# Scaled values on GpSimd, the keys' second half projected last, GpSimd's norms dealt out over the pairs

### Which function is being tuned?

```python
q, k, v = heads(ln(ln(x)) @ Wq), *heads(ln(ctx) @ Wkv)      # 16 heads of 64
attn = softmax(clip(q @ k.T * 64 ** -0.5, -11.0, 11.0))
x = x + (attn @ v) @ Wo + bo
h = ln(x)
top_vals, top_idx = top_k(h @ Wg, 2)                        # 8 experts
comb = (one_hot(top_idx) * softmax(top_vals)).sum() * alpha
x = x + sum_e(comb[e] * (gelu(ln_e(h) @ fc1[e] + b1[e]) @ fc2[e] + b2[e]))
```

### What does the change do?

The scaling of the values moves from VectorE to GpSimd, with a semaphore `vals_scaled` that `values` waits for. The last three chunks of a pair change order: the values' halves go to slots 5 and 6 and the keys' second half to slot 7; `chunk_no` counts chunks in that order. GpSimd's program goes pair by pair: first the scaling for the next pair, then the roots and norms that the pair is given. The norm of the next latents on ScalarE moves from units 0 to 3 of the pair m == 1 to units 4 to 7.

```diff
@@ -427,7 +427,7 @@
     ctx_stats_done, ctx_moments, ctx_root_done = sem("ctx_stats_done"), sem("ctx_moments"), sem("ctx_root_done")
     lat_normed, ctx_normed = sem("lat_normed"), sem("ctx_normed")
     turned, affine_done, hi_copied, split_done = sem("turned"), sem("affine_done"), sem("hi_copied"), sem("split_done")
-    proj_ready, proj_hi, proj_split = sem("proj_ready"), sem("proj_hi"), sem("proj_split")
+    proj_ready, proj_hi, proj_split, vals_scaled = sem("proj_ready"), sem("proj_hi"), sem("proj_split"), sem("vals_scaled")
     scores_ready, exp_done, clip_done, hi_done, lo_done = (
         sem("scores_ready"), sem("exp_done"), sem("clip_done"), sem("hi_done"), sem("lo_done"))
     pv_done, o_rec_done, attn_done = sem("pv_done"), sem("o_rec_done"), sem("attn_done")
@@ -444,7 +444,12 @@
 
     UNITS_ALL, PAIRS = B * KI * UNITS, B * KI
     LAST = B - 1
-    CHUNK_AT = {0: 0, 2: 1, 5: 2, 6: 3, 7: 4}
+    CHUNK_AT = {0: 0, 2: 1, 5: 3, 6: 4, 7: 2}
+
+    def chunk_no(pair, c):
+
+        return pair * CHUNKS + 1 + (c if pair == 0 else list(CHUNK_AT.values()).index(c))
+
     TURN_AT = {(2, 3): 0, (2, 4): 1, (4, 4): 2, (5, 4): 3, (6, 4): 4, (7, 3): 5}
     OUT_TAIL = 2
     SCATTER_AT = 7
@@ -506,7 +511,7 @@
 
         kind, *at = item
         if kind == "proj":
-            return proj_split, at[0] * CHUNKS + at[1] + 1
+            return proj_split, chunk_no(*at)
         if kind == "attn":
             return at_lo, at[0] + 1
         if kind == "turn":
@@ -657,10 +662,16 @@
         def centred(out, src, mean, root):
             return pool.tensor_scalar(out, src, mean, root, ALU.subtract, ALU.mult)
 
-        def context_norm(b):
+        def context_norm(b, tokens):
             pool.wait_ge(ctx_root_done, b + 1)
-            for t in range(ST):
+            for t in tokens:
                 centred(ctx_in[:, t, :], ctx_in[:, t, :], ctx_mean_var[:, t, 0:1], ctx_root[:, t:t + 1]).then_inc(ctx_normed, 1)
+
+        def scaled_values(pair):
+            for half in range(2):
+                pool.wait_ge(proj_hi, chunk_no(pair, 3 + half))
+                v, v_s = (a[:, pair % 2, half * 4:half * 4 + 4, :, 0:DH].rearrange("p t h d -> p (t h) d") for a in (vals, vals_s))
+                pool.tensor_scalar(v_s, v, 1 / LO_SCALE, None, ALU.mult).then_inc(vals_scaled, 1)
 
         def gate_norm(b):
             pool.wait_ge(g_root_done, b + 1)
@@ -674,20 +685,27 @@
 
         latents_root(0)
         context_root(0)
+        scaled_values(0)
         for b in range(B):
-            if b < LAST:
-                latents_root(b + 1)
-            if b > 0:
-                gate_root(b - 1)
-                gate_norm(b - 1)
-            if b < LAST:
-                context_root(b + 1)
-                context_norm(b + 1)
-            if b > 0:
-                twice_norm(b - 1)
-            if b > 0:
-                for i in range(2 * NT):
-                    scatter(b - 1, i // 2, i % 2)
+            for m in range(KI):
+                pair = b * KI + m
+                if pair + 1 < PAIRS:
+                    scaled_values(pair + 1)
+                if m == 0 and b < LAST:
+                    latents_root(b + 1)
+                if m == 1 and b > 0:
+                    gate_root(b - 1)
+                    gate_norm(b - 1)
+                if m == 2 and b < LAST:
+                    context_root(b + 1)
+                    context_norm(b + 1, range(6))
+                if m == 3 and b < LAST:
+                    context_norm(b + 1, range(6, ST))
+                if m == 3 and b > 0:
+                    twice_norm(b - 1)
+                if b > 0 and m == step("rows", b)[0]:
+                    for i in range(2 * NT):
+                        scatter(b - 1, i // 2, i % 2)
         pool.wait_ge(acc_cleared, 16)
         pool.wait_ge(acc_set, LAST * 16)
         for t in range(TILES):
@@ -729,7 +747,7 @@
             ins.then_inc(affine_done, 1)
 
         def proj_hi_part(pair, c):
-            act.wait_ge(proj_ready, pair * CHUNKS + c + 1)
+            act.wait_ge(proj_ready, chunk_no(pair, c))
             src, parity = ps[:, bank_of("proj", pair, c)], pair % 2
             if c == 0:
                 act.activation(qrys[:, parity, 0], src, ACT.Copy, scale=1 / W_SCALE).then_inc(proj_hi, 1)
@@ -832,9 +850,9 @@
                     if u == 2:
                         act.wait_ge(wo_loaded, 16)
                         act.activation(wo_hi[:], wo_in, ACT.Copy, scale=W_SCALE).then_inc(w_hi_done, 1)
-                    if b < LAST and m == 1 and j < NT:
-                        latent_norm(b + 1, j)
-                        latent_norm(b + 1, j + 1)
+                    if b < LAST and m == 1 and j >= NT:
+                        latent_norm(b + 1, j - NT)
+                        latent_norm(b + 1, j - NT + 1)
         X.gelu(act, 0, 0)
         act.wait_ge(pv_done, UNITS_ALL)
         for t in range(TILES):
@@ -909,7 +927,7 @@
             dve.tensor_tensor(lo_, whole, hi_, ALU.subtract).then_inc(split_done, 1)
 
         def proj_lo_part(pair, c):
-            dve.wait_ge(proj_hi, pair * CHUNKS + c + 1)
+            dve.wait_ge(proj_hi, chunk_no(pair, c))
             src, parity = ps[:, bank_of("proj", pair, c)], pair % 2
             if c == 0:
                 lo_of(qrys[:, parity, 1], src, qrys[:, parity, 0], 1 / W_SCALE).then_inc(proj_split, 1)
@@ -918,9 +936,7 @@
                 lo_of(keys_lo[:, parity, t], src, keys_hi[:, parity, t], 1 / W_SCALE).then_inc(proj_split, 1)
             else:
                 t = slice((c - 3) * 4, (c - 2) * 4)
-                v, v_s, v_lo = (a[:, parity, t, :, 0:DH].rearrange("p t h d -> p (t h) d")
-                                for a in (vals, vals_s, vals_lo))
-                dve.tensor_scalar(v_s, v, 1 / LO_SCALE, None, ALU.mult)
+                v, v_lo = (a[:, parity, t, :, 0:DH].rearrange("p t h d -> p (t h) d") for a in (vals, vals_lo))
                 lo_of(v_lo, src.rearrange("p (t d) -> p t d", d=DH), v, 1 / W_SCALE).then_inc(proj_split, 1)
 
         def clip(u):
@@ -1365,7 +1381,7 @@
                     pe.wait_ge(split_done, b * 6 + 2)
                 if c == 1:
                     pe.wait_ge(split_done, b * 6 + 4)
-                if c == 2:
+                if c in (2, 4):
                     pe.wait_ge(split_done, b * 6 + 6)
             if pair == 0 and c in (0, 1, 3):
                 pe.wait_ge(w_lo_done, (1, 2, 0, 3)[c])
@@ -1378,9 +1394,9 @@
             pair, st = divmod(u, UNITS)
             parity = pair % 2
             if st == 0:
-                pe.wait_ge(proj_split, pair * CHUNKS + 2)
+                pe.wait_ge(proj_split, chunk_no(pair, 1))
             if st == 4:
-                pe.wait_ge(proj_split, pair * CHUNKS + 3)
+                pe.wait_ge(proj_split, chunk_no(pair, 2))
             if u >= 2:
                 pe.wait_ge(exp_done, u - 1)
             t = slice(st * P, (st + 1) * P)
@@ -1395,12 +1411,14 @@
         def values(u):
             pair, st = divmod(u, UNITS)
             parity, slot = pair % 2, u % P_RING
+            if st % 4 == 0:
+                pe.wait_ge(vals_scaled, 2 * pair + st // 4 + 1)
             if st == 0:
-                pe.wait_ge(proj_split, pair * CHUNKS + 4)
+                pe.wait_ge(proj_split, chunk_no(pair, 3))
                 if pair > 0:
                     pe.wait_ge(attn_done, pair)
             if st == 4:
-                pe.wait_ge(proj_split, pair * CHUNKS + 5)
+                pe.wait_ge(proj_split, chunk_no(pair, 4))
             pe.wait_ge(lo_done, u + 1)
             for h in range(2):
                 for n in range(NT):
```

### What did one profiled run look like?

One profiled execution on the slowest core, in us unless ns is written; L12 is line 12 of the kernel. 1 busy time (PEld: TensorE's weight loads), 2 busy tenths in 40 slices (PEclk: granted clock), 3 DMA queues, 4 the chain that ended last, 5 costly groups with the idle time before them and its releaser, 6 DMA issues.

```text
span 1006.3 us, 32782 instructions
## 1 busy us (share of the span) xinstructions
PE 922.5 (92%) x13118; PEld 655.1 (65%) x13118; DVE 892.5 (89%) x1618; ACT 806.9 (80%) x1279; POOL 265.2 (26%) x211
## 2 busy tenths in 40 slices
PE   3889999999899999989999999999778988999995
PEld 2456667677567767656776766766566756777773
DVE  6999999999999999999999999999969999666663
ACT  5888898888889898888989888887768877666662
POOL 3024300002780003278000408003004352223222
PEclk9999999999999999999999999999989999999998
DMA  7700000170000027000002400001484473322221
GB/s 278 201 2 2 3 2 2 46 193 23 2 2 2 2 65 218 23 2 2 3 2 72 149 23 2 2 3 45 162 297 106 106 212 71 49 45 49 46 43 22
DMA packets 51457, 64.95 MB, mean 65 GB/s; under 512 B 3392, under 2 KB 47312, under 8 KB 51184
## 3 DMA queue, kind: packets, MB, share of 16 engines
q1 hardware_dynamic: 43648, 53.07, 17.0%
q0 software_dynamic: 7232, 9.60, 5.6%
q10 hardware_dynamic: 432, 0.19, 0.1%
HBM read 33.80 MB, written 29.05 MB: 62 GB/s over the span
## 4 chain that ended last, share of the span: by engine, by line
DVE 48%; PE 20%; DMA 11%; ACT 10%; issue 8%; SPq 1%; POOL 1%; DVEq 0%; POOLq 0%; ACTq 0%
DVE space L934 16%; DMA out<-xf 9%; DVE space L929 8%; DVE w L869 6%; ACT space L757 4%; PE ps L1391 4%; PE ps L1349 3%; PE ps L1454 2%; ACT space L750 2%; PE ps L1355 2%; DVE space L942 2%; PE ps L1408 2%; PE ps L1412 1%; PE ps L1410 1%; DVE xf L263 1%
## 5 line engine op out<-in xcount | busy, mean ns | idle before, releaser
L934 DVE SCALAR_TENSOR_TENSOR space<-space 128x1024 f16<-128x1024 f16 x256 | 311.7, 1220 | 13.1 <-ACT space L757 12.5
L757 ACT ACTIVATE space<-space 128x1024 f16<-128x1024 f32 x256 | 268.0, 1056 | 67.3 <-DVE space L929 66.8
L750 ACT ACTIVATE space<-ps 128x1024 f32<-128x1024 f32 x256 | 247.7, 1024 | 13.6 <-PE ps L1391 13.4
L1408 PE MATMUL ps<-w,space 128*128 128x65 f16 x2048 | 212.7, 195 | 23.3 <-DVE space L934 16.6
L1408 PEld LDWEIGHTS ps<-w,space 128*128 128x128 f16 x2048 | 188.6, 98 | 50.3 <-issue 26.0
L1410 PE MATMUL ps<-w,space 128*128 128x64 f16 x2048 | 212.5, 193 | 0.0
L1412 PE MATMUL ps<-spare,space 128*128 128x65 f16 x2048 | 212.2, 194 | 0.0
L1410 PEld LDWEIGHTS ps<-w,space 128*128 128x128 f16 x2048 | 187.6, 99 | 10.0
L1391 PE MATMUL ps<-w 64*128 64x512 f16 x1536 | 188.0, 378 | 0.0
L1412 PEld LDWEIGHTS ps<-spare,space 128*128 128x128 f16 x2048 | 187.7, 97 | 0.0
L929 DVE TENSOR_SCALAR space<-space 128x1024 f32<-128x1024 f32 x256 | 167.9, 692 | 4.2 <-ACT space L750 3.3
(11 more groups left out here) (217 smaller groups left out, 1560.5 us busy)
## 6 DMA issues: line engine op xcount, KB each, us to landing
rows_by_expert<-blank SPq DMA_DIRECT2D x32, 530.0 KB, 10.9
w_even<-in_L_ffn_fc_w SPq DMA_DIRECT2D x12, 512.0 KB, 5.6
w_odd<-in_L_ffn_fc_w SPq DMA_DIRECT2D x12, 512.0 KB, 7.3
xf<-rows_by_expert SPq DMA_DIRECT2D x39, 132.5 KB, 2.1
w_even<-in_ctx SPq DMA_DIRECT2D x4, 1024.0 KB, 6.1
space<-in_L_ffn_fc_w SPq DMA_DIRECT2D x8, 512.0 KB, 7.7
x<-in_x SPq DMA_DIRECT2D x4, 512.0 KB, 6.8
space<-in_L_xattn_Wkv SPq DMA_DIRECT2D x2, 1024.0 KB, 13.9
```

The source lines that it names most:

```text
L750: act.activation(expo[:, u % E_RING], ps[:, bank:bank + 2, :].rearrange("p a b -> p (a b)"), ACT.Exp, scale=DH ** -0.5, bias=math.log(LO_S ...
L757: act.activation(p_hi[:, u % P_RING], expo[:, u % E_RING], ACT.Copy, scale=1 / LO_SCALE).then_inc(hi_done, 1)
L934: dve.scalar_tensor_tensor(out=p_lo[:, u % P_RING], in0=p_hi[:, u % P_RING], scalar=-LO_SCALE, in1=expo[:, u % E_RING], op0=ALU.mult, op1= ...
L1408: pe.matmul(o_ps(h, n, OW), p_hi[:, slot, w], vals[:, parity, st, h, 0:OW], start=st == 0 and n == 0, stop=False, skip_group_check=True)
```

### How long did it take before?

| | before |
|---|---|
| median of 3 runs | 1007.83 us (1007.4 to 1009.74) |
| the profiled execution | 1008.02 us, span 1006.3 us |
| PE busy | 922.5 us (92%) |
| DVE busy | 892.5 us (89%) |
| ACT busy | 806.9 us (80%) |
| POOL busy | 265.2 us (26%) |
| chain that ended last, by engine | DVE 48%, PE 20%, DMA 11%, ACT 10%, issue 8% |

### What was predicted before the run?

VectorE was taken to pace the attention loop, TensorE close behind. Near 15 us of relief, half counted as lost to TensorE, left about 7.5 us; likeliest 1000.5 us, 8 times in 10 between 994 and 1010 us.

### What happened to the run time?

Faster: a run takes 0.55% less time than it did.

| | before | after |
|---|---|---|
| median | 1009.74 us (5 runs, 1007.4 to 1012.1) | 1003.86 us (5 runs, 1002.23 to 1005.11) |
| ratio of the times | | 0.9945, 95% interval 0.9929 to 0.996 |
| profiled execution | 1008.02 us, span 1006.3 us | 1005.11 us, span 1003.3 us |

The account below looks back on a forecast made before the run.

Parts of the forecast that it names:

- 64 scalings cost about 15 us of VectorE: Attention loop, VectorE: dropping two scalings per pair, 64 x 0.20 us plus about 2, frees near 15 us.
- VectorE's other operations keep their lengths beside a busy GpSimd: Attention loop, VectorE: its remaining operations get no longer; the projection split takes 0.68 us in both places.
- TensorE becomes the bound, so half is lost: Attention loop: TensorE, with only 0.4 points more slack, bounds part of the time; about 7.5 us counted.
- GpSimd needs 4.1 us for 512 f16 elements: GpSimd's scaling of the values: about 4.1 us each by length, 8.3 us per pair of 21.0, slack 4 us.
- The slow path to 1030 us: GpSimd's f16 scaling takes 8 us instead of 4, every pair's values wait; slower by over 0.3% given 0.17.
- The new order costs nothing: End of each pair: the keys' second half, now last, is wanted only with the next pair's fifth unit; no cost.

### Why was the prediction right, and where its steps were not?

The forecast was 1000.5 us, 7.3 us faster; the kernel took 1003.86 us, 5.5 us faster by the ratio. The total came out near, in part by luck: a price was left out (VectorE's clips became longer), a gain was left out (the dealt-out norms), and the loss expected from TensorE was larger than the idle time that the change brought.

**Main cause.** VectorE paces most of the attention loop before the change (54% of the loop's part of the chain that ended last, TensorE 25%), and it gave up 64 scalings. Over the loop of 31 pairs, 14.3 us of its time went to them, each counted from its start to the start of the next operation. In the same count its clips took 5.9 us more, its low parts 1.6 us more, and idle time 0.7 us more; what is left is, within 0.1 us, the loop's gain of 6.2 us. The clips' part is GpSimd's scaling: with the scaling left out on both engines, 5.6 us of clips are gone again. Of the low parts' 1.6 us, 0.6 go with it. With the scaling put back on VectorE and the rest of the change kept, the kernel took 1006.86 us: moving the scaling is worth 3.0 us, and the other parts of the change 2.4 us by the ratio. The start of the loop came 0.6 us later.

**"64 scalings cost about 15 us of VectorE"** held: 14.3 us in the loop. With the scaling simply left out of the kernel before, it took 1001.85 us, about 8 us less. So even relief without a price on VectorE would not have brought 15.

**"VectorE's other operations keep their lengths beside a busy GpSimd"** failed, and it was the largest miss. It was read from the low part of a projection, which reads PSUM; that one stays at 0.68 us in every run. The clip, f32 in SBUF, does not: 16 of the 19 that start while the scaling runs take about 1.09 us instead of 0.69. The mean of all 256 rose from 692 to 717 ns. With the scaling done twice it rose to 785 ns, and the time to 1024.51 us, though there TensorE also waited 7.3 us for scaled values. With the scaling held back until the clips were done it fell to 696 ns, and the time to 1001.7 us, which the noise does not separate from 1003.86 for certain. The warning stood in the rows that the prediction used: VectorE's f16 scaling took 0.41 us instead of 0.20 beside a norm, and that was counted as a detail of the relief, not as a price for other operations. The trace before had clips of up to 0.89 us beside those norms, too. The Trainium skill, page "GPSIMD Engine Reference", section "Key points", says that GpSimd shares its SBUF interfaces with VectorE and contends with VectorE instructions "in a 2-port perf mode or with two SBUF inputs". The trace agrees in which operations are hit: the clip (0.69 to 1.09 us) and, seldom, the low part with two SBUF inputs (1.22 to 1.66 us) are, the operation with a PSUM input is not (0.68 us). Not each overlap costs: with the change as made, 50 of the 52 low parts that begin during a scaling keep their 1.22 us.

**"TensorE becomes the bound, so half is lost"** was right in direction, and its size came near for more than one reason. With the scaling left out of the kernel before, 7.8 us of the 14.1 us freed reached the loop, so 45% was lost. Of the 6.3 us lost, 4.1 us are idle time of VectorE; the rest is clips, low parts and projection parts that took a little longer. Of the idle time, 2.5 us are in the pairs where most of the next batch is turned, and in the one looked at TensorE's scores came late. In pairs without such work and without a stretched clip the full 0.38 us arrived: 20.06 us instead of 20.44. With the change as made VectorE's idle time grew by 0.7 us only; TensorE's part of the chain in the loop still rose from 25% to 44%, so the two engines are now even there.

**"GpSimd needs 4.1 us for 512 f16 elements"** was twice too long: 1.93 us on average, and 1.48 us at the least. It had been scaled by element count from f32 norms of 2.08 us for 256. The conclusion, that GpSimd keeps up, held for that reason all the more: in the loop's trace no wait of TensorE is put down to a scaling. The slow path to 1030 us did not come about.

**"The new order costs nothing"** held for the chunks: alone, the order left the time where it was (ratio 1.0, 0.999 to 1.0009). But nothing was counted for dealing out the norms, and by subtraction they were worth something: with the scaling back on VectorE and the rest kept, the kernel took 1006.86 us against 1009.74, a ratio of 0.9976. VectorE's scalings no longer fell on a norm (289 ns on average, not 315), which is 1.7 us of it if it all counts; the rest has not been traced to one place, nor have the norms been told apart from the later norm on ScalarE.

What stays open: with the scaling left out of the changed kernel the loop was 4.3 us shorter in its profile and the median only 2.2 us lower (1001.66 us). The intervals of the two medians overlap. What the stretched operations cost in time is therefore about 2 to 4 us, and not better known than that.

### What carries over to other kernels?

Work moved from a saturated VectorE to an idle GpSimd has a price on VectorE, and the price depends on what starts beside it: look in the rows of before for one VectorE operation that is longer while GpSimd runs, and ask which others read SBUF in the same way. Where GpSimd's work has slack, place its start behind the operations that suffer; here one more wait took 1.7 us off the loop and 2.2 us off the median with no work removed, the latter not clear of noise. Relief on the pacing engine is best counted pair by pair, for in a few stretches another engine paces and takes it.

### What did the runs show of the hardware?

- For the clip, the penalty hangs on which starts first. All 24 clips begun before GpSimd's scaling keep 0.66 to 0.69 us (357.22, with the scaling at 358.14); 16 of the 19 begun during one take 1.07 to 1.13 us each. The penalty is about 0.40 us wherever in the scaling they begin, and with a scaling of 2.15 us (270.49) a clip begun 0.59 us into it ended before it did.
- For the low part, with two SBUF inputs, it hangs on how soon after the scaling's start it begins. In the kernel with the scaling behind the clips, a low part begun 0.02 us after a scaling took 1.66 us, one begun 0.37 us after it 1.32 us, and those begun 0.46 us after it or later 1.21 to 1.23 us, as alone.
- GpSimd pays as well. Its f16 tensor-scalar with a constant, 512 elements, took 1.48 us at the least and 1.93 us on average; in the kernel with the scaling behind the clips, 1.49 us was usual where it began beside an operation that reads PSUM, 2.04 us where it began beside a low part.
- GpSimd's f32 tensor-scalar with a mean and a root per row took 2.08 us for 256 elements before the change and 2.27 us after.
- A second f16 scaling behind the first cost 20.7 us, against the 2 to 4 us of the first: it meets clips that the first misses (58 stretched instead of 16), and in four places TensorE waited for it.
